# Graph network kernel: attention's s2 row read back from memory, probabilities transposed by DMA, attention's PSUM banks alternating by half, its stages at other steps

## The diff under test

The s2 column is no longer turned on TensorE (except for the last pair): SyncE stores it to memory and loads it back as one row broadcast to all partitions, in the stages store_s2 and load_s2. The probabilities are split into two float16 parts before they are transposed instead of after, and both parts go through one DMA transpose; TensorE's transposes of them are gone, and ScalarE and VectorE read them from SBUF and not from PSUM. Gather and attend use s_bank for half 0 and w_bank for half 1; before, all gathers used s_bank and all attends w_bank. Dots of group 1, scores, softmax and the split stand at other steps. In the diff below the lines that only declare semaphores and tiles are cut.

```diff
 SIDE:
-    (2, 1): [("scores", 0, -1)],
-    (2, 2): [("neighbours", 1, 1, 0, 0)],
-    (2, 3): [("softmax", 0, -1)],
+    (2, 1): [("softmax", 0, -1), ("dots", 1, 0, -1)],
+    (2, 2): [("neighbours", 1, 1, 0, 0), ("split_probs", 0, -1), ("probs_transpose", 0, -1)],
+    (2, 3): [("dots", 1, 1, -1)],
-    (2, 5): [("neighbours", 1, 1, 1, 0)],
-    (2, 6): [("probs_transpose", 0, -1)],
+    (2, 5): [("neighbours", 1, 1, 1, 0), ("store_s2", 1, -1)],
-    (3, 2): [("neighbours", 0, 2, 0, 0), ("dots", 1, 0, -1)],
+    (3, 2): [("neighbours", 0, 2, 0, 0)],
-    (3, 4): [("update", 1, 1, 0, 0), ("split_state", 1, 2, 0, 0), ("transpose", 1, 2, 0, 0), ("dots", 1, 1, -1)],
+    (3, 4): [("update", 1, 1, 0, 0), ("split_state", 1, 2, 0, 0), ("transpose", 1, 2, 0, 0)],
-    (4, 0): [("update", 1, 1, 1, 0), ("split_state", 1, 2, 1, 0), ("transpose", 1, 2, 1, 0), ("scores", 1, -1),
+    (4, 0): [("update", 1, 1, 1, 0), ("split_state", 1, 2, 1, 0), ("transpose", 1, 2, 1, 0),
              ("load_att", 0, 0), ("store", 0, -1)],
-    (4, 2): [("neighbours", 1, 2, 0, 0), ("softmax", 1, -1)],
+    (4, 2): [("neighbours", 1, 2, 0, 0), ("split_probs", 1, -1), ("probs_transpose", 1, -1)],
-    (4, 5): [("probs_transpose", 1, -1), ("apply_gnn", 0, 1), ("neighbours", 1, 2, 1, 0)],
+    (4, 5): [("apply_gnn", 0, 1), ("neighbours", 1, 2, 1, 0)],
+    (1, 6): [("scores", 0, -1)],
+    (3, 6): [("scores", 1, -1)],
+    (4, 1): [("softmax", 1, -1)],
+    (1, 1): [("store_s2", 0, -1)],
+    (1, 3): [("load_s2", 0, -1)],
+    (2, 7): [("load_s2", 1, -1)],
 TAIL: ("split_probs", a) is put ahead of each ("probs_transpose", a)
...
         def scores_bank(p, a):
-            return hn_bank if after_gates(p) and a == 1 else s_bank
+            return (s_bank, hn_bank)[a]
         def gather_bank(p, half):
-            return r_bank if after_gates(p) and half == 1 else s_bank
+            return (s_bank, r_bank if after_gates(p) else w_bank)[half]
         def attend_bank(p, half):
-            return (z_bank, nb_bank)[half] if after_gates(p) else w_bank
+            return (z_bank, nb_bank)[half] if after_gates(p) else (s_bank, w_bank)[half]
...
 SyncE:
+                def store_s2(p, a):
+                    if not after_gates(p):
+                        sp.wait_ge(dots_ready, per_group(p, a))
+                        sp.dma_start(s2_dram[a], s2[a][:]).then_inc(s2_stored[a], 16)
+                def load_s2(p, a):
+                    if not after_gates(p):
+                        sp.wait_ge(s2_stored[a], per_load(p))
+                        wait_reached(sp, sum_ready, per_group(p, a) - 1)
+                        sp.dma_start(s2_row[:].rearrange("q t b -> q (t b)"),
+                                     s2_dram[a].rearrange("t b -> (t b)").unsqueeze(0).broadcast_to(
+                                         [P, T])).then_inc(s2_landed[a], 16)
+                def probs_transpose(p, a):
+                    sp.wait_ge(prob_lo_ready, per_group(p, a))
+                    sp.sem_inc(sp_step, 1)
+                    wait_reached(sp, gather_done, per_chunk(p, a, 0) - 1)
+                    sp.sem_inc(sp_step, 1)
+                    sp.dma_start_transpose(pt_s[:].rearrange("p s b t -> p (s b) t"),
+                                           prob_s[:].rearrange("p s b t -> p (s b t)")).then_inc(pt_landed[a], 16)
...
 TensorE:
                 def scores(p, a):
+                    if not after_gates(p):
+                        return
                     pe.wait_ge(dots_ready, per_group(p, a))
...
-                def probs_transpose(p, a):
-                    pe.wait_ge(prob_ready, per_group(p, a))
-                    for b in range(GROUP):
-                        last = nc.tensor.transpose(s_bank[:, b * P:(b + 1) * P], prob[:, b, :], ident[:])
-                    last.then_inc(probs_t_done, 1)
                 def gather(p, a, half):
                     n = per_chunk(p, a, half)
                     pe.wait_ge(u_lo_ready, per_group(p, a))
-                    pe.wait_ge(pt_lo_ready, per_group(p, a))
+                    pe.wait_ge(pt_landed[a], per_load(p))
...
-                    elif half == 1:
-                        pe.wait_ge(vt_lo_ready, n - 1)
+                    elif not after_gates(p):
+                        wait_reached(pe, out_ready, n - 2 + (half == 0))
+                    else:
+                        pe.wait_ge(sum_ready, per_group(p, a))
...
                 def attend(p, a, half):
...
-                    else:
-                        wait_reached(pe, out_ready, n - 2 if after_gates(p) else n - 1)
+                    elif after_gates(p):
+                        pe.wait_ge(out_ready, n - 2)
...
 ScalarE:
                 def softmax(p, a):
                     act.wait_ge(minus_max_ready, per_group(p, a))
-                    wait_reached(act, probs_t_done, per_group(p, a) - 1)
...
-                def probs_transpose(p, a):
-                    act.wait_ge(probs_t_done, per_group(p, a))
-                    wait_reached(act, gather_done, per_chunk(p, a, 0) - 1)
-                    nc.scalar.activation(pt_hi[:].rearrange("p b t -> p (b t)"), s_bank[:], ACT.Copy,
-                                         scale=PSCALE).then_inc(pt_hi_ready, 1)
+                def split_probs(p, a):
+                    act.wait_ge(prob_ready, per_group(p, a))
+                    if a == 1:
+                        act.wait_ge(pt_landed[0], per_load(p))
+                    else:
+                        wait_reached(act, pt_landed[1], per_load(p - 1))
+                    nc.scalar.activation(prob_s[:, 0], prob[:], ACT.Copy, scale=PSCALE).then_inc(prob_hi_ready, 1)
...
 VectorE, scores:
-                    dve.wait_ge(s2_done, n)
+                    if after_gates(p):
+                        dve.wait_ge(s2_done, a + 1)
+                        row = scores_bank(p, a)[:].rearrange("p (b t) -> p b t", b=GROUP)
+                    else:
+                        dve.wait_ge(s2_landed[a], per_load(p))
+                        row = s2_row[:].rearrange("p t b -> p b t")
...
 VectorE, split_probs (probs_transpose before):
-                    dve.wait_ge(pt_hi_ready, n)
-                    nc.vector.scalar_tensor_tensor(pt_lo[:].rearrange("p b t -> p (b t)"), s_bank[:], PSCALE,
-                                                   pt_hi[:].rearrange("p b t -> p (b t)"), ALU.mult,
-                                                   ALU.subtract).then_inc(pt_lo_ready, 1)
+                    dve.wait_ge(prob_hi_ready, n)
+                    nc.vector.scalar_tensor_tensor(prob_s[:, 1], prob[:], PSCALE, prob_s[:, 0], ALU.mult,
+                                                   ALU.subtract).then_inc(prob_lo_ready, 1)
```

More of the change, by code:

```diff
@@ L126 @@
         ("dots", 0, 1), ("scores", 0), ("apply_att", 1), ("split_att", 1), ("softmax", 0), ("dots", 1, 0),
-        ("dots", 1, 1), ("probs_transpose", 0), ("scores", 1), ("gather", 0, 0), ("gather", 0, 1),
-        ("softmax", 1), ("attend", 0, 0), ("probs_transpose", 1), ("attend", 0, 1), ("store", 0), ("gather", 1, 0),
+        ("dots", 1, 1), ("split_probs", 0), ("probs_transpose", 0), ("scores", 1), ("gather", 0, 0), ("gather", 0, 1),
+        ("softmax", 1), ("attend", 0, 0), ("split_probs", 1), ("probs_transpose", 1), ("attend", 0, 1), ("store", 0), ("gather", 1, 0),
         ("gather", 1, 1), ("attend", 1, 0), ("attend", 1, 1), ("store", 1)]
@@ L596, in graph_blocks @@
         u_lo = both("u_lo", [P, GROUP, D], F16)
-        s12 = both("s12", [P, GROUP, 2], F32)
+        s1 = both("s1", [P, GROUP], F32)
+        s2 = both("s2", [P, GROUP], F32)
+        s2_row = sb("s2_row", [P, P, GROUP], F32)
+        s2_dram = [nc.dram_tensor(f"s2_dram{a}", [P, GROUP], F32, kind="Internal").ap() for a in range(2)]
         row_scale = both("row_scale", [P, GROUP], F32)
@@ L610, in graph_blocks @@
         prob = sb("prob", [P, GROUP, P], F32)
-        pt_hi = sb("pt_hi", [P, GROUP, P], F16)
-        pt_lo = sb("pt_lo", [P, GROUP, P], F16)
+        prob_s = sb("prob_s", [P, 2, GROUP, P], F16)
+        pt_s = sb("pt_s", [P, 2, GROUP, P], F16)
         row_max = sb("row_max", [P, GROUP], F32)
@@ L640, in graph_blocks @@
         res_t_done = sem("res_t_done")
-        gather_done, s2_done, probs_t_done, attend_done = (sem("gather_done"), sem("s2_done"), sem("probs_t_done"),
-                                                       sem("attend_done"))
+        gather_done, s2_done, attend_done = sem("gather_done"), sem("s2_done"), sem("attend_done")
+        pt_landed = [sem(f"pt_landed{a}") for a in range(2)]
+        s2_stored = [sem(f"s2_stored{a}") for a in range(2)]
+        s2_landed = [sem(f"s2_landed{a}") for a in range(2)]
         hn_ready, tanh_r_ready, n_ready, tanh_z_ready = (sem("hn_ready"), sem("tanh_r_ready"), sem("n_ready"),
@@ L646, in graph_blocks @@
         relu_att_ready = sem("relu_att_ready")
-        u_hi_ready, vt_hi_ready, prob_ready, pt_hi_ready = (sem("u_hi_ready"), sem("vt_hi_ready"),
```

(39 more changed lines are left out.)

## The program it belongs to

```python
# layer 1, for each graph; h = relu(layernorm(x)), x is layer 0's output
Wh = h @ W.T
s1, s2 = Wh @ a[0, :256], Wh @ a[0, 256:]
e = leaky_relu(s1[:, :, None] + s2[:, None, :], negative_slope=0.2)
e = where(adj == 0, -inf, e)
att = where(adj == 0, 0, softmax(e, axis=-1))
x = x + einsum('bij,bjo->bio', att, Wh)
```

## The kernel as it stood

| what | value |
|---|---|
| median of 3 runs | 1865.62 us (1865.58 to 1867.99) |
| the profiled execution's own time | 1866.37 us |
| its span | 1864.6 us |
| TensorE busy | 1797.0 us (96%) |
| VectorE busy | 1420.2 us (76%) |
| ScalarE busy | 1028.3 us (55%) |
| GpSimd busy | 346.5 us (19%) |
| DMA packets' share of 16 engines' span, main queue | 26.7% |
| mean granted TensorE clock | 0.993 |

### Its profile

The page is one execution under the profiler, slowest core; times in us unless marked ns, Lnnn a source line. Parts: engine busy times, 40 slices in busy tenths (PEclk is TensorE's granted clock), DMA queues, the critical chain, the costliest instruction groups (busy, mean ns, idle before and its releaser), DMA issues.

```text
span 1864.6 us, 32405 instructions
## 1 busy us (share of the span) xinstructions
PE 1797.0 (96%) x10620; PEld 958.6 (51%) x10620; DVE 1420.2 (76%) x2801; ACT 1028.3 (55%) x1822; POOL 346.5 (19%) x778
## 2 busy tenths in 40 slices
PE   6999999999999999999999999999999999999995
PEld 5444555545555455555545555454554545555453
DVE  6667787777877877877777877777877777877776
ACT  5555555555555546555555556555555555555543
POOL 1022030311303122030310303113031220303101
PEclk9999999999999999999999999999999999999998
DMA  3323232322313223222222313223222322323111
GB/s 103 73 63 69 52 77 48 87 59 56 87 36 90 51 52 88 56 73 51 73 68 51 93 31 101 45 56 90 56 74 45 77 70 51 73 51 84 29 47 51
DMA packets 292000, 120.50 MB, mean 65 GB/s; under 512 B 207489, under 2 KB 291969, under 8 KB 291969
## 3 DMA queue, kind: packets, MB, share of 16 engines
q1 hardware_dynamic: 291968, 120.11, 26.7%
HBM read 52.96 MB, written 16.78 MB: 37 GB/s over the span
## 4 chain that ended last, share of the span: by engine, by line
issue 58%; POOL 13%; DVE 9%; PE 8%; ACT 7%; DMA 3%; POOLq 1%; ACTq 0%; DVEq 0%; SPq 0%
DMA ht_s<-h_s 3%; PE z_bank L318 3%; PE r_bank L318 2%; POOL ln_gnn L310 2%; DVE n_pre L887 2%; POOL ln_att L310 2%; ACT relu_gnn L270 2%; DVE dot_terms L933 1%; PE hn_bank L318 1%; ACT tanh_r L819 1%; PE in_bank L318 1%; ACT relu_att L270 1%; DVE stats_att L248 1%; ACT u_hi L845 1%; POOL ln_att L306 1%
## 5 line engine op out<-in xcount | busy, mean ns | idle before, releaser
L824 ACT ACTIVATE n_out<-n_pre,bih 128x512 f32<-128x512 f32 x192 | 137.9, 718 | 255.0 <-DVE n_pre L887 252.8
L318 PE MATMUL hn_bank<-ht_s,wh_hi 128*128 128x512 f16 x768 | 228.4, 379 | 1.7 <-PEq L426 1.7
L318 PE MATMUL r_bank<-ht_s,wh_hi 128*128 128x512 f16 x768 | 228.4, 379 | 0.0
L318 PE MATMUL z_bank<-ht_s,wh_hi 128*128 128x512 f16 x768 | 228.4, 379 | 0.0
L882 DVE SCALAR_TENSOR_TENSOR n_pre<-tanh_r,hn_b 128x512 f32<-128x512 f32 x192 | 146.2, 761 | 68.1 <-ACT tanh_r L819 65.1
L814 ACT ACTIVATE hn_b<-hn_bank,b_hn,down 128x512 f32<-128x512 f32 x192 | 147.5, 768 | 77.8 <-PE hn_bank L318 77.8
L819 ACT ACTIVATE tanh_r<-r_bank,b_rz,down 128x512 f32<-128x512 f32 x192 | 147.4, 768 | 68.9 <-PE r_bank L318 68.8
L833 ACT ACTIVATE ht_s<-ht 128x512 f16<-128x512 f32 x128 | 80.5, 629 | 186.7 <-DVE ht L903 186.7
L351 DVE TENSOR_TENSOR nb_lo<-nb_bank,nb_hi 128x512 f16<-128x512 f32 x192 | 131.2, 683 | 67.7 <-ACT nb_hi L347 67.6
L295 POOL TENSOR_TENSOR ln_gnn<-stats_gnn 128x4 f32<-128x4 f32 x32 | 12.9, 404 | 901.9 <-DVE stats_gnn L248 901.9
L828 ACT ACTIVATE tanh_z<-z_bank,b_rz,down 128x512 f32<-128x512 f32 x192 | 146.9, 765 | 35.9 <-PE z_bank L318 35.9
(11 more groups left out here) (180 smaller groups left out, 4053.2 us busy)
## 6 DMA issues: line engine op xcount, KB each, us to landing
x_in<-in_x_dram SPq DMA_DIRECT2D x32, 512.0 KB, 4.1
x_res<-in_x_dram SPq DMA_DIRECT2D x32, 512.0 KB, 4.1
out_dram<-x_out SPq DMA_DIRECT2D x32, 512.0 KB, 5.0
adj_in<-in_adj_dram SPq DMA_DIRECT2D x32, 256.0 KB, 4.2
adj_att<-in_adj_dram SPq DMA_DIRECT2D x32, 256.0 KB, 4.3
h_s<-ht_s SPq DMA_TRANSPOSE x128, 3.0
ht_s<-h_s SPq DMA_TRANSPOSE x64, 3.2
raw_ih<-in_L_gnn_w_ih_dram SPq DMA_DIRECT2D x2, 384.0 KB, 3.9
```

What stands on the lines that cost most here:

```text
L318: last = nc.tensor.matmul(bank_ap, w, d, start=start and i == 0, stop=stop and i == len(todo) - 1)
L824: nc.scalar.activation(n_out[c][:], n_pre[c][:], ACT.Tanh, bias=bih[:, 4 + c:5 + c]).then_inc(n_ready, 1)
```

## Forecast, written ahead of the run

The prediction took TensorE to bound the kernel: 1865.6 us, less 64 (4.2 us a pair over 15 pairs), plus 2 given back through attend, plus 5 in the tail, about 1809 us; range 1796 to 1834 us.

## On the chip

Change in run time: -1.5%.

The changed kernel takes 1837.84 us (median of 4 runs, 1836.8 to 1839.06) against 1865.86 us for the kernel before (4 runs): ratio 0.9848, 95% interval 0.9831 to 0.9865. It is faster by 28 us, half of the 57 us that were forecast, and 1837.84 us lies above the range of 1796 to 1834 us.

The account below looks back on a forecast made before the run.

Parts of the forecast that it names:

- TensorE bounds the kernel, and what leaves its stream counts nearly one for one: Mid stretch: TensorE busy 110.9 of 113 us, VectorE 87.6; removed s2 and probabilities' transposes save 1.84 us a pair.
- The gap ahead of the probabilities' transposes: On TensorE, between the preceding matmul and the probabilities' transposes: 0.6 us lost, taken as once a pair, would go.
- The single bank of the gathers makes the second gather wait for vt_lo: At the second gather: 1.63 us each plus about 0.16 hidden would go; 2 us given back in all through attend.
- VectorE could give back a few us a pair: In slot 3, scores beside updates and attends could cost a few us a pair; reason the range reaches further up.
- The tail loses 5 us to the DMA transposes: In the tail nothing hides the DMA transposes: two groups, about 5 us together lost.
- The way to slower: SyncE's in-order waits and DMA traffic make TensorE wait some 3 us for each of 32 groups, about 96 us: 1905 us.

## Review

### Why the gain was half of what was forecast

The main cause, first. The change's gain comes from TensorE's stream. Most of its missing half was lost to ScalarE's and VectorE's lateness, above all to one wait that the change leaves in place: at step (4, 5) ScalarE waits 3.0 us for GpSimd's layer norm (2.1 us before) with nb_hi, the evacuation of the neighbours' bank, behind it in its in-order queue, and in the kernel before with the gather's evacuation further behind. With the two stages of that step exchanged (neighbours ahead of apply_gnn) and nothing else, the changed kernel fell from 1837.8 to 1819.6 us, and the kernel before from 1867.9 to 1843.4 us.

Point by point:

- *TensorE bounds the kernel, and what leaves its stream counts nearly one for one.* Right as to the bound. For the transposes 1.84 us a pair were forecast and 1.75 measured, from the distances between starts.
- *The gap ahead of the probabilities' transposes, 0.6 us once a pair, goes.* Right: 0.61 us before, no such stage after.
- *The single bank of the gathers makes the second gather wait for vt_lo (the low part of the first gather's result, from VectorE), 1.79 us a pair, and this goes, but for 2 us in all that attend may inherit.* This is the step that failed. The wait was real (1.77 us from starts), but its releaser, vt_lo, was only the last link. vt_lo was late because ScalarE had stood in front of the layer norm. The exchange in the kernel before took the wait away with the one bank kept. The changed kernel no longer has the wait at the gather, but the lateness came out at TensorE's next needs: about 0.55 us at step (5, 1) for nb_lo, the low part of a neighbours' sum, about 0.8 at (2, 5) for nb_lo again, where 0.25 had been lost before, and about 0.5 at other steps, most of it for tanh_r, ScalarE's r gate. That is 1.9 us a pair in all where the kernel before lost 2.6, so that waits gave back 0.7 us a pair and not the 2.4 of the forecast: some 25 us in 15 pairs, where 2 were allowed for. VectorE's and ScalarE's lateness stood in the upper end of the range, and at nothing in the sum. The Trainium skill, "Perfetto Trace Analysis", section Matmuls, says that independent matmul groups should rotate through different PSUM banks so that an evacuation overlaps the next group's matmuls. Here the wait at the gather is gone, as the rule says, and little was gained, since the evacuating engine was itself behind; the banks were not changed by themselves.
- *VectorE could give back a few us a pair, so the range reaches up.* Right in kind, and too small a share of the range. The addition of the scores reads the loaded row with a stride of four elements and takes 1.10 us instead of 0.685; with the row read as it lies, which gives the values to the wrong graphs and serves as a price alone, the kernel took 1824.5 us, 13 us less, about all of 15 times 0.84 us. The new steps for scores and dots leave VectorE no room in slot 2: moving one 1.4 us stage of dots a step later made the kernel 12 us slower.
- *The tail loses 5 us to the DMA transposes.* Nearly: the tail grew by 6.6 us, and with TensorE's transposes put back for the last pair alone it shrank by 6.0 us in the profiled execution and the median by 4.4.
- *The way to slower: late landings and SyncE's order, 3 us a group.* It did not occur in this size. From 200 to 1650 us TensorE was held by a DMA once, for 0.8 us. The probabilities' transpose took 3.6 us at the median, with seven steps to land for group 0 and five for group 1 (the forecast gave both seven). Loaded s2 rows that landed late held VectorE four times, 1.8 us in all.

The account from the two traces: 34.0 us gained up to the start of the last pair, 1.7 in its slots, 6.6 lost in the tail, 29.1 against spans that differ by 29.6. With the exchange, the unstrided addition (again with values of the wrong graphs) and TensorE's transposes in the tail together the kernel took 1807.4 us. The forecast's own terms without given-back waits and without a loss in the tail come to 1865.6 - 64 = 1802 us; that execution's first pair started 4.3 us later than in the kernel before, so the two agree within about 2 us. Their agreement says that the terms were sized well, and not that the new banks earned the one for vt_lo: in the kernel before, the exchange alone took that wait away.

With the exchange in both kernels the change is worth about 24 us (1843.4 to 1819.6, timed in different rounds). In a few pairs an extra wait appears after the change. Where TensorE lost over 1 us ahead of the r gate of step (2, 5) (in one pair of the changed kernel, of 111.35 us among others of 110.15, and in four pairs of two other kernels with the loaded row), the addition of the scores had just waited 0.8 to 1.5 us for its s2 row to land, whose load stands three steps ahead of its use. So the added row loads go with these waits. One other extra wait, of 0.8 us, is for a state's transpose. Why these DMAs were late was not tried, nor was the load issued sooner. What else stays open: the banks and the placing of scores were not undone by themselves.

### What to carry to other kernels

A wait's releaser may be only its last link. Before a wait is booked as the worth of a new buffer or bank, follow the releaser back on its own engine: if that engine sat idle for something else shortly before, the buffer may only move the wait, where the order of that queue removes it. On an in-order engine, put evacuations that the bounding engine needs ahead of stages that start with a wait for a slow engine. And when a saturated engine gets less to do, list for each of its inputs how much sooner it will now be wanted, and what stands in the way.

### What the runs showed of the hardware

- A float32 addition of 128x512 on VectorE with one operand at a stride of 16 bytes in SBUF took 1.10 us, against 0.685 us with the operand contiguous. The Trainium skill, "SBUF — State Buffer", section Door 1: The DMA port swizzle, states that SBUF has lines of 16 bytes and that each access that crosses to a new line pays a penalty; here every element lies in a new line, and the trace agrees with 61% more time. The same note calls a stride of 4 float32 elements free; at just this stride the addition was slower, and the measurement decides.
- The probabilities' DMA transpose took 3.6 us at the median where the state's, of the same size, took 3.0; why is not settled.
- In the tail of the changed kernel (1792 to 1835 us) TensorE was busy 15.2 of 43 us and the mean granted clock was 0.72. The first gathers there, between 1814.9 and 1817.4 us, ran at a granted clock of 0.50 (1.2 of 2.4 GHz), after TensorE had been idle for 8.0 us, had turned four blocks in 1.1 us and been idle for 3.1 us more; they started 0.107 us apart on average, and not 0.056 as in the gates' part at clock 1.00.
